# A shorter lead of row-maximum items in the first head pair, and clipping by two one-sided halves in the last

## The edit

- `BEFORE` has 48 items in place of 60; each even step of the first pair takes three items in place of two from step 8 until the lead is 44 again (step 32). The event `shift 3` of the first pair goes from step 19 to 21, and `k 2` of the second pair from 21 to 19.
- Clipping: the rounded values are no longer clipped as a whole and copied by a predicate over zeros. They are split into a part above zero and one below, each clipped on its own side; `qturn` adds the two by matmuls with the identity. The probe on ACT and the clearing of the target are gone.
- For the last block `qturn`, its copy, `prod`, the addition and the output DMA go in halves over two banks.
- The last two units of the last pair are added to the row sums by POOL for both heads, in place of matmuls on their probabilities.
- Normalising of block 2 goes from step 36 to 37, its rounding from 37 to 38; ACT's root table is set at step 41; the bias of block 2 is added within the last clipping.

```diff
+START_ITEMS = 48
+CAUGHT_UP = FIRST + 2 * (2 * FIRST + AHEAD - START_ITEMS)
...
@@ FIRST_EVENTS
-    16: ("v", 1, 1), 17: ("q", 1, 1), 18: ("out", 0, 1), 19: ("shift", 0, 3), 20: ("v", 1, 2), 21: ("k", 1, 2),
+    16: ("v", 1, 1), 17: ("q", 1, 1), 18: ("out", 0, 1), 19: ("k", 1, 2), 20: ("v", 1, 2), 21: ("shift", 0, 3),
...
@@ LAST_WORK, LAST_HELP
-    29: ("round", 1), 31: ("measure", 2), 32: ("clip", 1), 35: ("invert", 2), 37: ("round", 2), 39: ("clip", 2),
-    43: ("measure", 3), 45: ("bias", 2), 46: ("invert", 3), 47: ("round", 3), 48: ("clip", 3),
+    29: ("round", 1), 31: ("measure", 2), 32: ("clip", 1), 35: ("invert", 2), 38: ("round", 2), 39: ("clip", 2),
+    43: ("measure", 3), 46: ("invert", 3), 47: ("round", 3), 48: ("clip", 3),
...
-    20: ("normalise", 0), 23: ("probe", 0), 28: ("normalise", 1), 30: ("probe", 1), 36: ("normalise", 2),
-    38: ("probe", 2), 46: ("normalise", 3), 47: ("probe", 3),
+    20: ("normalise", 0), 28: ("normalise", 1), 37: ("normalise", 2), 41: ("root set", 3), 46: ("normalise", 3),
...
+def items_before(now, u):
+
+    if now.is_first and u < CAUGHT_UP:
+        return START_ITEMS + 2 * (u - FIRST) + (u - FIRST + 1) // 2
+    return 2 * u + AHEAD
...
-    for k in (2 * u + AHEAD, 2 * u + AHEAD + 1):
+    for k in range(items_before(now, u), items_before(now, u + 1)):
...
@@ PE: qturn and prod
-                    pe.wait_ge(quant_done, arg + 1)
-                    for r in range(PER_BLOCK):
-                        mm = pe.transpose(last_bank(kind, arg)[:, P * r:P * (r + 1)], quant[arg % 2][:, P * r:P * (r + 1)], ident[:, :])
-                    mm.then_inc(filled[kind], 1)
+                    pe.wait_ge(quant_done, 2 * arg + 1)
+                    for to, at in last_banks(kind, arg):
+                        for c in range(at.start, at.stop, P):
+                            pe.matmul(to[:, c:c + P], above[arg % 2][:, c:c + P], ident[:, :], start=(c == at.start),
+                                      stop=False, skip_group_check=True)
+                    pe.wait_ge(quant_done, 2 * arg + 2)
+                    for to, at in last_banks(kind, arg):
+                        for c in range(at.start, at.stop, P):
+                            mm = pe.matmul(to[:, c:c + P], below[arg % 2][:, c:c + P], ident[:, :], start=False,
+                                           stop=True, skip_group_check=True)
+                        mm.then_inc(filled[kind], 1)
...
@@ PE: end_sums
+                pe.wait_ge(probs_done, UNITS * PAIRS - 1)
+                for r in range(PER_BLOCK):
+                    acc_ready_to(pe, pair, max(LAST_BY_VECTOR, PER_BLOCK * b + r))
                     for h in (A, B):
                         mm = pe.matmul(st_ps[0][:, 0, PER_BLOCK * h + r:PER_BLOCK * h + r + 1],
-                                       probs[(first + j) % RING][:, h, P * r:P * (r + 1)], ones[:, 0:1], start=False,
-                                       stop=(part == 1), skip_group_check=True)
+                                       acc[b % 2][:, h, P * r:P * (r + 1)], ones[:, 0:1], start=True, stop=True,
+                                       skip_group_check=True)
...
@@ PE and DVE, per step
-                    for of, k in found:
+                    for of, k in found[:2]:
                         item(of, k)
...
+                if not u % 2:
+                    for of, k in found[2:]:
+                        item(of, k)
...
@@ DVE: clip
-                link(dve.tensor_scalar(clipped[:, :], xq, ROUND, QB, ALU.subtract, ALU.min))
-                link(dve.tensor_scalar(clipped[:, :], clipped[:, :], -QB, scale_used[:, :], ALU.max, ALU.mult))
-                link(dve.tensor_scalar(clipped[:, :], clipped[:, :], 1e4, -1e4, ALU.min, ALU.max))
-                number = unclipped[:, :].bitcast(I32)
-                dve.wait_ge(probe_done, b + 1)
-                link(dve.tensor_tensor(number, unclipped[:, :], unclipped[:, :], ALU.is_equal))
-                dve.copy_predicated(quant[b % 2][:, :], number, clipped[:, :]).then_inc(quant_done, 1)
+                link(dve.tensor_scalar(unclipped[:, :], xq, ROUND, scale_used[:, :], ALU.subtract, ALU.mult))
...
+                dve.tensor_scalar(above[b % 2][:, :], unclipped[:, :], 0.0, top[:, :], ALU.max, ALU.min
+                                  ).then_inc(quant_done, 1)
+                dve.tensor_scalar(below[b % 2][:, :], unclipped[:, :], 0.0, bottom[:, :], ALU.min, ALU.max
+                                  ).then_inc(quant_done, 1)
+                dve.wait_ge(quant_done, 2 * b + 2)
+                if b == BLOCKS - 1:
+                    add_bias(BLOCKS - 2)
                 if b != BLOCKS - 2:
                     add_bias(b)
...
@@ POOL, per step
+                    if ends_all(now, u):
+                        if u == UNITS - 1:
+                            add_up(now, u - 1)
+                            add_up(now, u)
+                    else:
+                        add_up(now, u)
```

More of the change, by code:

```diff
@@ L108 @@
 }
-LAST_ADDED = PER_BLOCK * BLOCKS - 3
+LAST_BY_VECTOR = PER_BLOCK * BLOCKS - 3
 LAST_ROOTS = {18: (0,), 26: (1,), 34: (2,), 45: (3,)}
@@ L137 @@
     ("items", 18, 20), ("v", 3), ("items", 20, 22), ("unit", 2), ("items", 22, 24), ("values", 1),
[L138 to L143, removed]
+    ("shift", 1), ("unit", 3), ("items", 24, 26), ("k", 3), ("items", 26, 28), ("values", 2), ("items", 28, 30),
+    ("end", "k", 3), ("q", 3), ("items", 30, 32), ("values", 3), ("end", "q", 3), ("items", 32, 34), ("unit", 4),
+    ("items", 34, 36), ("v", 4), ("items", 36, 38), ("unit", 5), ("items", 38, 40), ("values", 4), ("v", 5),
+    ("items", 40, 42), ("unit", 6), ("items", 42, 44), ("values", 5), ("v", 6), ("items", 44, 46), ("sum", 0),
+    ("items", 46, 48), ("v", 7), ("unit", 7), ("end", "sum", 0),
 ]
@@ L275, in build @@
         fix = sb("fix", [P, TILES])
-        columns = sb("columns", [P, 7])
+        columns = sb("columns", [P, 8])
         drift = sb("drift", [P, TILES])
-        eps, bo_sb, scale_sb, scale_used, per_scale, warm, unround = (columns[:, n:n + 1] for n in range(7))
+        eps, bo_sb, scale_sb, scale_used, per_scale, warm, top, bottom = (columns[:, n:n + 1] for n in range(8))
         fbias_sb = sb("fbias_sb", [P, DIM])
@@ L315, in build @@
         round_done = sem("round_done")
-        probe_done = sem("probe_done")
         filled = {k: sem(f"filled_{k}") for k in PER_PAIR}
@@ L342, in build @@
         pool_chain = sem("pool_chain")
-        unclipped, clipped, quant_even, quantT = (
+        unclipped, above_even, below_even, quantT = (
             v_sb[0].rearrange("p t c -> p (t c)")[:, BLOCK * n:BLOCK * (n + 1)] for n in range(4))
-        quant = [quant_even, w_raw.rearrange("p n c -> p (n c)")]
+        above = [above_even, w_raw.rearrange("p n c -> p (n c)")]
+        below = [below_even, yT[:, 0:BLOCK]]
         ACC_POOL = [PER_BLOCK * (b + 1) - 1 for b in range(BLOCKS)]
@@ L371, in head_banks, with ends_all @@
                     (o_ps, B, (2, 3)))
-        def added_up(pair, u):
+        def ends_all(pair, u):
             b, j = UNIT[u]
-            return j > 0 and not (pair.is_last and b == BLOCKS - 1 and j > LAST_ADDED)
+            return pair.is_last and b == BLOCKS - 1 and j > LAST_BY_VECTOR
         def acc_ready_to(eng, pair, j):
-            wait(eng, acc_shared, shared_count(pair, BLOCKS - 1, j))
+            wait(eng, acc_shared, shared_count(pair, BLOCKS - 1, min(j, LAST_BY_VECTOR)))
             wait(eng, acc_pool, pair.count(ACC_POOL_PAIR, ACC_POOL0[BLOCKS - 1] + j))
@@ L470, in last_bank, with last_banks @@
             return max_ps[("qturn", "prod").index(kind)]
+        def last_banks(kind, arg):
+            if arg < BLOCKS - 1:
+                return [(last_bank(kind, arg), slice(0, BLOCK))]
+            second = {"qturn": st_ps[0][:, 0, :], "prod": st_ps[1][:, 0, :]}[kind]
+            return [(last_bank(kind, arg), slice(0, BLOCK // 2)), (second, slice(BLOCK // 2, BLOCK))]
         def spare(e):
@@ L604, in step @@
                     if kind == "prod":
-                        sp.wait_ge(drained["prod"], arg + 1)
-                        ts = slice(PER_BLOCK * arg, PER_BLOCK * (arg + 1))
-                        sp.dma_start(out_dram[:, ts, :], xn[:, ts, :]).then_inc(out_done, 16)
+                        for n, (_, at) in enumerate(last_banks(kind, arg)):
+                            sp.wait_ge(drained["prod"], arg + n + 1)
+                            ts = slice(PER_BLOCK * arg + at.start // P, PER_BLOCK * arg + at.stop // P)
+                            sp.dma_start(out_dram[:, ts, :], xn[:, ts, :]).then_inc(out_done, 16)
                     if kind in ("k", "q"):
@@ L629, in _ @@
             all_steps(step)
-            sp.wait_ge(out_done, 16 * BLOCKS)
+            sp.wait_ge(out_done, 16 * (BLOCKS + 1))
         @block.tensor
@@ L722, in event @@
                 elif kind == "qturn":
-                    pe.wait_ge(quant_done, arg + 1)
```

(80 more changed lines are left out.)

6 lines of the change are left out of this document (1 added, 5 removed).

## What the kernel has to compute

```python
q, k, v = (x_ln @ W).reshape(N, S, 16, 64).transpose(0, 2, 1, 3)   # for Wq, Wk, Wv
logits = einsum('nhid,nhjd->nhij', q, k) / 8 + causal
x = x + einsum('nhij,nhjd->nhid', softmax(logits), v) @ Wo + bo
scale = maximum(act_scale, 1e-05)
x_int = clip(round(layernorm(x) / scale), -127, 127)
x_dq = nan_to_num(x_int * scale, nan=0.0, posinf=10000.0, neginf=-10000.0)
out = x + einsum('bsi,oi->bso', x_dq, ternary_weight - 1.0) + bias
```

## Where the time went without the edit

| | |
|---|---|
| median of 3 runs | 876.07 us (875.12 to 878.71) |
| profiled execution | 875.25 us, its span 873.5 us |
| PE busy | 839.9 us (96%) |
| DVE busy | 715.2 us (82%) |
| POOL busy | 497.4 us (57%) |
| ACT busy | 388.6 us (44%) |
| share of PE in the chain that ended last | 87% |
| the same, DVE and POOL | 5% and 4% |

### Profiler output for the unedited kernel

The page is one execution under the profiler, slowest core; times in us unless marked ns, Lnnn a source line. Parts: engine busy times, 40 slices in busy tenths (PEclk is TensorE's granted clock), DMA queues, the critical chain, the costliest instruction groups (busy, mean ns, idle before and its releaser), DMA issues.

```text
span 873.5 us, 13103 instructions
## 1 busy us (share of the span) xinstructions
PE 839.9 (96%) x3957; PEld 503.5 (58%) x3957; DVE 715.2 (82%) x1706; ACT 388.6 (44%) x568; POOL 497.4 (57%) x472
## 2 busy tenths in 40 slices
PE   4898999999999999999999999999999999999984
PEld 3555555666556555656665665656655565555544
DVE  6877989787886989778887789878887789868895
ACT  4544344445434434444443434444434444336662
POOL 5755547654566456665467546674466554765650
PEclk9999999999999999999999999999999999999995
DMA  3213351233304341243302342052212334020000
GB/s 88 49 26 79 75 156 33 58 84 76 70 14 102 92 113 38 53 102 73 74 13 68 85 102 89 13 129 63 68 29 60 90 73 121 23 64 1 13 12 25
DMA packets 40264, 56.71 MB, mean 65 GB/s; under 512 B 6913, under 2 KB 17153, under 8 KB 39681
## 3 DMA queue, kind: packets, MB, share of 16 engines
q1 hardware_dynamic: 40192, 55.86, 26.3%
HBM read 4.33 MB, written 1.05 MB: 6 GB/s over the span
## 4 chain that ended last, share of the span: by engine, by line
PE 87%; DVE 5%; POOL 4%; issue 2%; ACT 1%; DMA 0%; POOLq 0%; DVEq 0%; ACTq 0%
PE o_ps L786 27%; PE max L749 17%; PE st L765 14%; PE st L768 14%; PE misc L714 3%; POOL acc L1381 3%; PE misc L691 3%; PE misc L642 2%; PE misc L644 2%; PE misc L643 2%; PE misc L655 1%; PE misc L657 1%; PE misc L656 1%; DVE part_max L1079 1%; POOL probs L1356 1%
## 5 line engine op out<-in xcount | busy, mean ns | idle before, releaser
L1381 POOL TENSOR_TENSOR acc<-acc,probs 128x512 f32<-128x512 f32 (+2 forms) x254 | 337.4, 1328 | 196.0 <-ACT probs L938 181.5
L938 ACT ACTIVATE probs<-st 128x1024 f32<-128x1024 f32 (+1 forms) x320 | 281.2, 896 | 363.2 <-PE st L768 359.1
L1079 DVE TENSOR_REDUCE part_max<-max 128x1 f32<-128x512 f32 x384 | 253.8, 682 | 48.1 <-PE max L749 45.6
L786 PE MATMUL o_ps<-probs,v 128*64 128x512 f32 (+3 forms) x1280 | 271.2, 542 | 3.5 <-POOL probs L1356 2.9
L1110 DVE TENSOR_TENSOR acc<-acc,probs 128x512 f32<-128x512 f32 (+2 forms) x190 | 165.7, 872 | 1.9 <-POOL probs L1356 0.9
L786 PEld LDWEIGHTS o_ps<-probs,v 128*64 128x64 f32 x1280 | 76.6, 136 | 130.3 <-issue 87.1
L1377 POOL TENSOR_TENSOR acc<-probs 128x512 f32<-128x512 f32 (+2 forms) x32 | 54.5, 1704 | 89.1 <-ACT probs L938 89.1
L1356 POOL TENSOR_SCALAR_AFFINE_SELECT probs<-probs 128x256 f32<-128x256 f32 x128 | 62.0, 484 | 51.7 <-ACT probs L938 51.6
L1084 DVE TENSOR_REDUCE part_max<-max 128x1 f32<-128x256 f32 (+1 forms) x188 | 76.6, 407 | 9.5 <-PE max L749 9.0
L1085 DVE CUSTOM_DVE_ANT_0 junk<-max,mask_qk 128x128 f32<-128x128 f32 x252 | 70.1, 278 | 4.6 <-PE max L749 4.5
L1006 DVE TENSOR_TENSOR stage<-misc,stage 128x512 fp32r<-128x512 f32 x56 | 38.6, 690 | 41.8 <-ACT stage L884 41.3
(11 more groups left out here) (198 smaller groups left out, 1276.4 us busy)
## 6 DMA issues: line engine op xcount, KB each, us to landing
kx_1a<-stage SPq DMA_DIRECT2D x32, 128.0 KB, 2.3
kx_1b<-stage SPq DMA_DIRECT2D x32, 128.0 KB, 2.3
qx_1a<-stage SPq DMA_DIRECT2D x32, 128.0 KB, 2.3
qx_1b<-stage SPq DMA_DIRECT2D x32, 128.0 KB, 2.3
v<-xn SPq DMA_DIRECT2D x4, 1024.0 KB, 4.7
kx_0a<-stage SPq DMA_DIRECT2D x24, 128.0 KB, 2.3
kx_0b<-stage SPq DMA_DIRECT2D x24, 128.0 KB, 2.3
qx_0a<-stage SPq DMA_DIRECT2D x24, 128.0 KB, 2.3
```

Of the source, the lines that this page charges most:

```text
L786: mm = pe.matmul(o_ps[HEAD * h:HEAD * (h + 1), c0:BLOCK], v_sb[pair.parity][:, j, HEAD * h:HEAD * (h + 1)], probs[u % RING][:, h, c0:BLOCK ...
L938: act.activation(probs[u % RING][:, :, c0:BLOCK], st_ps[u % 2][:, :, c0:BLOCK], ACT.Exp, scale=SCALE).then_inc(probs_done, 1)
L1079: dve.tensor_reduce(part_max[:, b, row, ch:ch + 1], logits[:, :], AX.X, ALU.max).then_inc(max_taken, 1)
L1381: pool.tensor_tensor(to[:, :, c0:BLOCK], to[:, :, c0:BLOCK], probs[u % RING][:, heads, c0:BLOCK], ALU.add).then_inc(acc_pool, 1)
```

## A guess before measuring

At the start PE and DVE take turns, neither full; in steps 8 to 32 PE has no gap and DVE is near full. 876.1 - 2.5 (first pair) - 3.5 (end) - 0.5 (blocks 0, 1) = 869.6 us, range 865.5 to 873.5.

## On the chip

The edit cost 0.51% of the run time.

The changed kernel took 881.82 us (median of 8 runs, 879.49 to 883.74), the kernel before 876.88 us beside it (8 runs, 874.84 to 880.07): a ratio of 1.0051, 95% interval 1.0027 to 1.0076. That is 0.5% slower; 869.6 us were predicted, in a range of 865.5 to 873.5. The profiled execution took 883.71 us, its span 881.9 us, 8.4 us more than the span before; it is one of the slower executions of the changed kernel, where the one before was one of the faster, so differences between the two traces are larger than the 4.9 us between the medians.

The account below looks back on a forecast made before the run.

Parts of the forecast that it names:

- Twelve items fewer shorten the start by 7 us: Start of the first pair: twelve items fewer take 8.4 us of DVE work out, making the stretch 7 us shorter.
- The items come back for 3 us of PE and 1.5 us of DVE: First pair, steps 8 to 32: twelve matmuls cost 3 us, DVE additions beside items 1.5 us; net with the start 2.5 gained.
- The normalising of block 2, moved one step, brings unit 39 about 2 us sooner: End of last pair, ACT: normalising (1.65 us) leaves a ready exponential's way; mask, values and last scores go about 2 us sooner.
- The row sums end 1.3 us sooner again, and the reciprocal comes sooner: End of last pair: dropping two sets of matmuls gains 1.3 us; bias addition (0.63 us) and memset leave the reciprocal's path.
- The identity matmuls hold up the root of block 3: End of last pair: block 2's identity matmuls, eight in 2.05 us, can delay block 3's root by over a microsecond.
- Blocks 0 and 1 give 0.5 us: Blocks 0 and 1: lighter DVE work and heavier PE work were to give about 0.5 us.
- The end as a whole: End of the last pair: 3.5 us gained after costs of identity matmuls; blocks 0 and 1 counted separately at 0.5 us.
- The strongest way to the other side: Steps 8 to 32: overfilled DVE stalls PE, 12 us back for 7; identity matmuls eat the end's gain: 881 us; slower 0.06.

## Review

### Why the prediction was wrong

It forecast 6.5 us faster and the kernel became 4.9 us slower. The end of the last pair was forecast rightly in sign and nearly in size; the start of the first pair failed, both in what the shorter start gives and in what the twelve deferred items cost. An item is a matmul into one of the two `max` banks and a reduction on DVE that empties it; a unit is one block of queries against one tile of keys, and its exponential marks its place in the trace.

**Twelve items fewer shorten the start by 7 us.** This failed in the changed kernel as it stands: from unit 0 to unit 8 its trace gains 1.0 us. The twelve items are not all that changed in that list: the projection of the last v tiles had moved behind the first row sum, whose bank it needs, and PE stood still for 4.00 us and then ran at half clock for 3 us. With that one order put back, the start was 5.9 us shorter than before in the trace, and the kernel took 877.1 us in place of 881.8. The estimate of 7 us was near for the items themselves, but the order of the list was never checked for what shares a bank.

**The items come back for 3 us of PE and 1.5 us of DVE.** This is the step that turned the sign. From unit 8 to unit 31 the kernel loses 10.6 us, 0.9 us for each deferred item, where 0.24 us for its matmul and 0.13 us for DVE were counted. Twelve matmuls of 0.24 us are 2.9 us of it, and PE is idle for 5.7 us, where it had no gap before; the last 2 us lie within matmuls that the trace counts as busy. The idle time isn't there because DVE was full: from 76 to 132 us DVE was busy for 46.31 of 56 us, less than before (48.87). The prediction had read its load from one stretch, 120 to 140 us, the fullest. The third item stood last on both engines, directly ahead of the two items of the next step, and on DVE behind the addition to the row sums, which itself can wait on POOL's (1.59 us in place of 0.68). Three items in a row met two banks, PE waited up to 1.4 us, and the scores stood behind the wait. With the third item set between the two units of values, and nothing else altered, PE's waits for DVE fell from 5.1 to 0.6 us (76 to 146 us) and the kernel took 877.6 us. The loss from unit 8 to unit 31 fell only from 10.6 to 7.9 us, as PE then lost about 0.4 us around each item that split a run of values (the products of the probabilities with v). With the extra reductions cut to 32 columns in the old order, 0.18 us in place of 0.68 each, it took 879.8 us and still lost 8.5 us there.

**The normalising of block 2, moved one step, brings unit 39 about 2 us sooner.** Right in size from where it acts: counted from unit 36 (840.25 us before, 852.48 after), the last exponential of the last pair starts 6.6 us later, and before it was 8.8 us.

**The row sums end 1.3 us sooner again, and the reciprocal comes sooner.** The first part was smaller than said: from the last exponential to the end of the row sums it took 4.87 us before (849.08 to 853.95) and 4.36 us after, so 0.5 us. POOL's last two additions are in that path now. The second part was right: the reciprocal behind block 3's root began 0.34 us after the root did, before 1.09 us. The identity matmuls hold up the root of block 3 as was said: they end at 869.3 us and ACT takes the root at 869.83, though DVE had the variances at 868.59.

**Blocks 0 and 1 give 0.5 us.** Wrong in sign: with the end alone changed, unit 31 of the last pair starts 0.8 us later, counted from unit 25, and unit 36 another 0.4 us. For block 0 identity matmuls of 2 us (16 at full clock) stand there in place of 0.6 us of transposes.

**The end as a whole.** 4 us were forecast; with the start as it was, the change of the end alone took 871.7 us against 877.1 us, a ratio of 0.9947 (0.9927 to 0.9967), 4.6 us by the ratio. In part this nearness is luck: two terms fell short (0.5 us for 1.3, a loss of 1.2 us for a gain of 0.5), while behind the last exponential its trace is 3.1 us shorter at a higher clock (0.76 against 0.58).

The strongest way to the other side was named rightly in kind (DVE stalls PE on the extra items and pays back more than was gained) but given little chance, and with the wrong reason: the order of the work, not its amount. That its 881 us lies beside the 881.8 us measured is luck: it had 7 us gained at the start and nothing at the end, where the start gained 1.0 us and the end won.

**The main cause of the measured outcome** is the change of the start. Alone it took 888.5 us against 877.1 us (ratio 1.0136, 1.0107 to 1.0165), while the end alone wins. Two orders account for most of that by the medians: with the v projection ahead of the sum and the third item between the values, and all else as in the changed kernel, it took 873.65 us against 877.67 us (0.9964, 0.9941 to 0.9987), 7.6 us less, by the ratios, than the change as it was. Its one trace, of an execution that took 877.4 us, shows 4.1 us of it up to unit 31, 3.9 of which the v projection alone gives as well. Even so no gain of the deferral is shown: with 60 items at the start the end alone stands at 0.9947. The start saves 5.7 us in that trace, and from unit 8 to unit 31 it loses 11.2 us, nearly twice that.

Open: why both orders together show almost no more in the trace than the v projection alone, while their medians differ by 3.5 us. The swapped events were not tried by themselves; no wait of PE in that stretch is for one of them.

### What to carry to other kernels

Work moved out of a slow start isn't free where it lands, though no engine is full there: count the buffers between the engines and see what stands directly ahead of and behind the moved piece, on each engine, before adding up its busy time. An extra item through two banks belongs where the engine that fills them has other work before the next two, and ahead of, not behind, an operation that can wait on a third engine; and the place itself has a price, here about 0.4 us for each item that splits a run of values. When a list is thinned out, look for neighbours that share a bank: the items taken out, or an order that slipped in with them, may have been what hid a wait of 4 us.

### What the runs showed of the hardware

Executions of one and the same kernel lie about 4 us apart, in some kernels along with the granted clock of PE: with the v projection ahead of the sum and the third item between the values, four executions with a mean clock of 0.992 to 0.994 took 873.1 to 873.9 us, and two with 0.988 took 877.4 and 877.5 us. The mean clock does not order them everywhere: of the kernel before, executions at 0.989 took 875.8 to 877.0 us and some at 0.985 took 874.1 to 874.9 us. In the tail, where PE has little to do, it differs between kernels too: with the start alone changed, the last 26.5 us ran wholly at 0.50 (1.2 GHz), in the kernel before the last 23.5 us at 0.57, with the whole change the last 21.9 us at 0.69, and with the v projection alone put back the last 19.7 us at 0.90:

```profile
854.00:873.70 19.70, 12.16 (x88) 10.79 (x88) 12.64 (x37) 4.77 (x10) 2.74 (x4) 0.90 0.10 28
```

In that kernel the span ends 19.9 us after its last exponential begins (853.82), in the changed kernel 22.8 us, with the same instructions in between. So a single trace can show or hide 3 us of an end like this, and the sum of parts (11.4 us lost and 5.4 us won, against 4.9 us for both) need not close better than that.

A DVE addition of 512 columns with both inputs in SBUF grew from 0.68 to 1.59 us when POOL was adding at the same time, and ended 0.56 us after POOL did. This holds over the whole trace of the changed kernel: the 37 such additions that met none of POOL's took 0.67 to 0.69 us; of the 77 that began during one of POOL's, 57 took longer than 0.72 us, up to 1.81 us. The kernel before has as many that began so, 77; new is what stands behind them. The row maxima of 512 columns, which read PSUM, were not touched: 214 began during an addition of POOL's and took 0.65 to 0.69 us.

The clock did not follow the idle time alone. At the start the kernel before and the one with the end alone changed have the same work and the same wait of PE for a reduction, 2.50 us; behind it the granted clock stayed 1.00 in the first (66 to 73 us) and was 0.50 in the second (70.2 to 73.6 us).

PE paid for an item between values. The values have weights of 64 columns, the items of 128. The values of the two heads start in pairs, 0.01 us apart, and the next pair 0.42 to 0.47 us later. Eight values in one run took 1.87 us to the next instruction; with an item of 512 columns in their midst it was 2.90 us, and without its wait of 0.38 us and its own 0.24 us that is 0.41 us more. An item of 256 columns that waited for nothing made it 2.33 us; such matmuls follow each other after 0.12 us elsewhere, so it cost 0.34 us beyond its own time.
